# A fused adapter and transformer block: batch 2's up projection and batch 1's norm and transposes move ahead of parts of batch 0's q, k, v

### What is the reference?

```python
# adapter: the weights of each batch are generated from h_lang (B x 64)
dWd = ((h_lang @ Wdd.T + bdd) * 0.1).reshape(B, BN, D)      # B=8, BN=128, D=256
dWu = ((h_lang @ Wdu.T + bdu) * 0.1).reshape(B, D, BN)
down = relu(einsum('bld,bnd->bln', x, Wd + dWd) + bd)
x = x + einsum('bln,bdn->bld', down, Wu + dWu) + bu
# block: cond gives g1, b1, g2, b2, a1, a2 for each batch
t = silu(t_embd @ W_t1.T + b_t1) @ W_t2.T + b_t2
g1, b1, g2, b2, a1, a2 = split(silu(t + c_embd) @ W_c.T + b_c, 6)
h = layernorm(x) * g1 + b1
q, k, v = split(h @ W_qkv.T + b_qkv, 3)                     # 16 heads of 16
x = x + (softmax(q @ k.T / 4) @ v @ W_o.T + b_o) * a1
h = layernorm(x) * g2 + b2
out = x + (gelu(h @ W_f1.T + b_f1) @ W_f2.T + b_f2) * a2
```

### Which lines change?

On TensorE, up of batch 2 moves from behind `h1_transpose(1)` to ahead of `project_q_first`, and `project_v_first` moves behind `conditions_columns` and `h1_transpose(1)`. On VectorE, batch 1's statistics are cut in two: the sums stand ahead of the scale and shift of batch 0, the rest, and now the norm of batch 1, ahead of `q_low(0)`; `x1_sum(2)` stands ahead of `k_low(0)`. The last two delta additions (8 batches each) become four: both halves for batches 0 and 1, then both for batches 2 to 7; up of batch 2 waits for all four. On GpSimd, batch 1's 1/sqrt and `biased(2)` go ahead of `wqkv_low(2)`.

```diff
@@ gpsimd
             wqkv_low(1)
-            pool.wait_ge(w_hi, 3)
-            wqkv_low(2)
             rstd_front(1)
             pool.wait_ge(h1_ready, 2)
             biased(2)
+            pool.wait_ge(w_hi, 3)
+            wqkv_low(2)
@@ vector
-            def stats(b, x, ready, bn, bn_ready, mv, st_ready, ve, ve_ready):
+            def sums(b, x, ready, bn, bn_ready):
                 dve.wait_ge(ready, b + 1)
                 for t in range(TT):
                     last = dve.bn_stats(bn[:, t, :], x[:, t, :])
                 last.then_inc(bn_ready, 1)
+
+            def moments(b, bn, bn_ready, mv, st_ready, ve, ve_ready):
                 dve.wait_ge(bn_ready, b + 1)
                 for t in range(TT):
                     last = dve.bn_aggr(mv[:, t, :], bn[:, t, :])
                 last.then_inc(st_ready, 1)
                 dve.wait_ge(st_ready, b + 1)
                 dve.tensor_scalar(ve[:, :], mv[:, :, 1], EPS, None, ALU.add).then_inc(ve_ready, 1)
+
+            def stats(b, x, ready, bn, bn_ready, mv, st_ready, ve, ve_ready):
+                sums(b, x, ready, bn, bn_ready)
+                moments(b, bn, bn_ready, mv, st_ready, ve, ve_ready)
@@ vector
-            def add_delta_cols(c0, nc_, at_):
-                dve.scalar_tensor_tensor(w_ad[:, :, c0:c0 + nc_].rearrange("p b c -> p c b"),
-                                         at_.rearrange("p (c b) -> p c b", b=B), DELTA_SCALE,
-                                         base[:, c0:c0 + nc_].unsqueeze(2).to_broadcast([128, nc_, B]),
+            def add_delta_cols(c0, nc_, at_, b0=0, b1=B):
+                dve.scalar_tensor_tensor(w_ad[:, b0:b1, c0:c0 + nc_].rearrange("p b c -> p c b"),
+                                         at_.rearrange("p (c b) -> p c b", b=B)[:, :, b0:b1], DELTA_SCALE,
+                                         base[:, c0:c0 + nc_].unsqueeze(2).to_broadcast([128, nc_, b1 - b0]),
                                          ALU.mult, ALU.add).then_inc(delta_ready, 1)
@@ vector
-            add_delta_half(0)
-            add_delta_half(1)
+            add_delta_half(0, 0, 2)
+            add_delta_half(1, 0, 2)
+            add_delta_half(0, 2, B)
+            add_delta_half(1, 2, B)
             x1_sum(0)
             stats1(0)
             x1_sum(1)
             dve.wait_ge(pe_cond, 3)
             modulation(0, 4)
             norm1(0)
+            sums(1, X[:, 1], x1_ready, bn1, bns1_ready)
             dve.wait_ge(h1tr_done, 1)
             whole_of(h1T_f, (B_H1, M_BANKS[1]), 0, M_G1, M_B1, 1).then_inc(h1T_f_ready, 1)
             dve.wait_ge(h1T_f_ready, 1)
             dve.wait_ge(h1T_hi, 1)
             cut(h1T[0][1][:, :, :], h1T_f[:, :, :], h1T[0][0][:, :, :]).then_inc(h1T_lo, 1)
-            stats1(1)
+            moments(1, bn1, bns1_ready, mv1, st1_ready, ve1, ve1_ready)
+            norm1(1)
             q_low(0)
-            norm1(1)
+            x1_sum(2)
             k_low(0)
...
-                x1_sum(b + 2)
+                if b >= 1:
+                    x1_sum(b + 2)
                 stats1(b + 2)
@@ tensor
                 if b >= 1:
                     pe.wait_ge(x1_ready, b)
+                if b == 2:
+                    pe.wait_ge(delta_ready, NCHUNK // 2 + 3)
@@ tensor
             h1_transpose(0)
             down(3)
+            up(2)
             project_q_first()
             project_k_first()
-            project_v_first()
             conditions_columns()
             h1_transpose(1)
-            up(2)
+            project_v_first()
             conditions_rows()
```

More of the change, by code:

```diff
@@ L831, in add_delta, with add_delta_half @@
                 add_delta_cols(n * 64, 64, bank(2 + n % 2))
-            def add_delta_half(half):
+            def add_delta_half(half, b0, b1):
                 dve.wait_ge(deltaT_done, NCHUNK // 2 + half)
-                add_delta_cols((NCHUNK // 2 - 1) * 64 + 32 * half, 32, PS[:, 3 - half, 0:256])
+                add_delta_cols((NCHUNK // 2 - 1) * 64 + 32 * half, 32, PS[:, 3 - half, 0:256], b0, b1)
             def modulation(c0, at_):
```

### What did one profiled run look like?

One profiled execution on the slowest core, in us unless ns is written; L12 is line 12 of the kernel. 1 busy time (PEld: TensorE's weight loads), 2 busy tenths in 40 slices (PEclk: granted clock), 3 DMA queues, 4 the chain that ended last, 5 costly groups with the idle time before them and its releaser, 6 DMA issues.

```text
span 334.0 us, 6661 instructions
## 1 busy us (share of the span) xinstructions
PE 307.0 (92%) x2644; PEld 237.0 (71%) x2644; DVE 209.1 (63%) x418; ACT 207.5 (62%) x416; POOL 109.6 (33%) x100
## 2 busy tenths in 40 slices
PE   0698889979999899999999999999999999999996
PEld 0232237778879668769769769868977977967995
DVE  0032217676998876777686776787686787721852
ACT  0323024547666874779759759777777886886561
POOL 5000624555352450660440440331233233143220
PEclk9999999999999999999999999999999999999999
DMA  7999999959835325333043034024223201001010
GB/s 286 424 422 422 422 389 407 413 183 330 285 158 190 128 88 197 163 97 96 2 139 116 2 93 146 16 67 126 66 60 102 94 25 41 2 16 52 1 33 31
DMA packets 17743, 52.89 MB, mean 158 GB/s; under 512 B 2080, under 2 KB 4768, under 8 KB 14256
## 3 DMA queue, kind: packets, MB, share of 16 engines
q1 hardware_dynamic: 17712, 52.46, 42.9%
HBM read 41.82 MB, written 10.50 MB: 157 GB/s over the span
## 4 chain that ended last, share of the span: by engine, by line
PE 76%; DMA 8%; ACT 6%; DVE 6%; issue 2%; POOL 1%; SPq 1%; ACTq 0%; DVEq 0%; POOLq 0%
PE PS L958 36%; PE PS L1158 9%; PE PS L1140 7%; DMA ring<-wdelta_in 6%; PE PS L1116 5%; PE PS L1260 4%; PE PS L989 2%; DMA base<-base_in 2%; PE PS L982 2%; ACT h2T_hi L496 2%; PE PS L973 2%; PE PS L1168 2%; PE PS L996 1%; DVE negmax L784 1%; PE PS L1284 1%
## 5 line engine op out<-in xcount | busy, mean ns | idle before, releaser
L784 DVE TENSOR_REDUCE negmax<-PS 128x2 f32<-128x512 f32 x128 | 82.4, 685 | 15.3 <-PE PS L1116 12.5
L653 ACT ACTIVATE probs<-PS 128x512 f32<-128x512 f32 x128 | 69.6, 598 | 29.3 <-PE PS L1140 28.5
L371 POOL TENSOR_TENSOR rs<-ve,neghalf 128x2 f32<-128x2 f32 x16 | 13.8, 864 | 89.8 <-DVE ve L719 89.3
L958 PE MATMUL PS<-wf_hi,g_hi 128*128 128x256 f32 x128 | 38.8, 303 | 0.0
L958 PE MATMUL PS<-h2T_hi,wf_hi 128*128 128x256 f32 x124 | 38.2, 308 | 0.0
L1260 PE MATMUL PS<-ring,hbd 128*32 128x512 f32 x128 | 26.3, 697 | 10.7 <-DMA base<-base_in 10.1
L958 PE MATMUL PS<-wf_lo,g_hi 128*128 128x256 f32 x128 | 36.2, 283 | 0.0
L958 PE MATMUL PS<-wf_hi,g_lo 128*128 128x256 f32 x128 | 36.0, 282 | 0.0
L958 PE MATMUL PS<-h2T_lo,wf_hi 128*128 128x256 f32 x124 | 35.0, 282 | 0.0
L958 PE MATMUL PS<-h2T_hi,wf_lo 128*128 128x256 f32 x124 | 35.0, 282 | 0.0
L1158 PE MATMUL PS<-probs,v_all 128*32 128x256 f32 x512 | 34.3, 385 | 0.2 <-ACT probs L653 0.2
(11 more groups left out here) (140 smaller groups left out, 670.3 us busy)
## 6 DMA issues: line engine op xcount, KB each, us to landing
ring<-wdelta_in SPq DMA_DIRECT2D x15, 1024.0 KB, 17.1
qk_scr<-qk_parts SPq DMA_DIRECT2D x7, 1024.0 KB, 4.7
q_stack<-qk_scr SPq DMA_DIRECT2D x24, 256.0 KB, 3.2
k_stack<-qk_scr SPq DMA_DIRECT2D x24, 256.0 KB, 3.4
wf_f<-wf_in SPq DMA_DIRECT2D x2, 1024.0 KB, 13.3
a<-a_scr SPq DMA_DIRECT2D x8, 256.0 KB, 3.3
out<-X SPq DMA_DIRECT2D x7, 256.0 KB, 2.6
ring<-wdelta_in SPq DMA_DIRECT2D x2, 512.0 KB, 19.6
```

The source lines that it names most:

```text
L371: pool.tensor_tensor(rs[:, :], ve[:, :], neghalf[:, :], ALU.pow).then_inc(rs_ready, 1)
L653: act.activation(probs[s % 2][:, j].rearrange("p t q -> p (t q)"), bank(S_BANKS[n % 3]), ACT.Exp, scale=DH ** -0.5).then_inc(exp_done, 1)
L784: dve.tensor_reduce(negmax[:, :, r * NE * G + e * G + g], bank2(banks[n % len(banks)]), AX.X, ALU.max, negate=True).then_inc(sm_read, 1)
L958: m = pe.matmul(out_, lhs[a], rhs[c], start=first and i == 0 and a == c == 0, stop=last and i == n - 1 and a == 1, **kw)
```

### How fast was the old version?

| what | before |
|---|---|
| time, median of 3 (range) | 337.28 us (336.31 to 337.57) |
| the profiled execution: its own time, its span | 335.83 us, 334.0 us |
| granted TensorE clock, mean | 0.999 |
| busy in the span: PE, PEld, DVE, ACT, POOL | 307.0, 237.0, 209.1, 207.5, 109.6 us |
| PE busy in 60:66, 66:72, 72:78 | 6.00, 3.60, 5.87 us of 6.00 each |
| DVE, ACT, POOL busy in 66:72 | 4.08, 2.88, 3.38 us |
| DMA share and GB/s in 60:66, 66:72 | 1.02 and 411, 0.44 and 162 |
| the last two delta additions on DVE (line 824, 128x256 each) | start 49.50, together 1.05 us |
| up of batch 0 on PE (line 982) | starts 50.61 |

### What was predicted before the run?

TensorE was taken as busy nearly throughout, its 2.40 us hole ended by a chain from batch 1's transposes. Transposes 0.9 us sooner plus 0.1 for split deltas made 1.0 us, giving 336.3 us, 8 in 10 between 335.0 and 337.6.

### What happened to the run time?

Change in run time: -0.73%.

The changed kernel takes 334.63 us (median of 4 runs, 334.52 to 334.81); the kernel before takes 337.31 us in the same comparison (336.31 to 337.57). The ratio is 0.9927, with a 95% interval of 0.9906 to 0.9947: 2.7 us faster. The profiled executions differ by less: 335.83 us with a span of 334.0 us before, 334.81 us with a span of 333.0 us after. So the traces show 1.0 us. Of the other 1.7 us, 1.5 lie with the kernel before, whose traced execution took 335.83 us against a median of 337.31, and 0.2 with the changed kernel, whose traced execution is the slowest of its four.

A forecast was written before the change was run, and what follows sets the result against it.

The forecast's parts named there:

- The chain that ends the hole: Before batch 2's transposes: the 2.40 us hole ends by a chain from batch 1's transposes over ScalarE, GpSimd and VectorE's norm.
- The sum of the order: On TensorE: transposes gain 0.9 us net from moving v and up, split deltas add 0.1 us; sum 1.0 us.
- the split deltas: At up of batch 0: freed from an addition ended at 50.55 us, but down of batch 1 stands ahead; 0.1 us gained.
- the small hole ahead of q: On TensorE, 57.00 to 57.33 us, between down of batch 3 and q: up of batch 2 goes partly into it.
- Up of batch 2: On TensorE, moved ahead of q: takes 0.87 us, partly in a small hole, so q is delayed 0.54 us net.
- The rival with the condition's weights: At the condition's matmuls, wanted 0.9 us sooner: 1 MB of weights lands late, TensorE waits, 338.5 us; no separate chance given.
- The rival with 1/sqrt: On GpSimd: batch 2's 1/sqrt runs without the low part ahead, the whole hole goes, 334.9 us; no separate chance given.
- Behind it TensorE is packed and carries the gain on to the end: 336.3 us: On TensorE behind the hole: no further idle absorbs the 1.0 us gain, so the kernel ends at 336.3 us.

### Why was the prediction wrong?

The change made the kernel 2.7 us faster (337.31 to 334.63 us), and two things make it up. The larger is TensorE's clock, about 1.5 us: the median of before lies so far above its traced execution, and the same 1.5 us was lost in its second trace. In most executions the kernel before ran part of batch 2's front at half clock, shortly behind a hole of 2.40 us in TensorE's work, and with the hole at 1.69 us that was seen no more. The other is order, 1.0 us between the two traced spans: v of batch 0 no longer stands ahead of batch 1's transposes on TensorE. The 0.2 us that are left are what the changed kernel's traced execution lies above its median. The forecast was 336.3 us, 335.0 to 337.6; it had the order and not the clock.

- **The chain that ends the hole.** It was said that batch 2's transposes wait on a chain from batch 1's transposes over ScalarE, GpSimd's low part, and 1/sqrt behind it in GpSimd's order. That held, with one thing left out: before, batch 2's variance was ready at 67.47 us, 0.02 behind the low part's end, so 1/sqrt waited for both. With the early up it was ready 1.5 us ahead of the low part's end. With v put back ahead of batch 1's transposes, and GpSimd's order with it, batch 2's came 1.43 us later and the time was 336.94 us, ratio 1.0001 against before.
- **The sum of the order.** Minus 1.44 for v, plus 0.54 for up of batch 2, minus 0.1 for the split deltas was to bring 1.0 us. Measured from the first down on, up of batch 0 came 0.10 us earlier (2.39 us instead of 2.49), batch 1's transposes 0.97 us (14.34 instead of 15.31) and batch 2's 1.13 us (19.90 instead of 21.03). The span fell by 1.0 us. That this is just the forecast is in part luck, as two small terms that weren't in the sum nearly cancel: the first down, and all behind it, 0.09 us later in the traced execution, and the chain between the two transposes 0.16 us shorter (5.56 us instead of 5.72), nearly all of it between the low part's start and the 1/sqrt's. The hole shrank to 1.69 us, not to 1.5: the forecast took the whole 0.9 us off it, but 0.33 of these are the small hole ahead of q (57.00 to 57.33 us) that up was to fill, so by its own terms about 1.8 was left, and the shorter chain took 0.16 more. Over more executions the order may be worth somewhat more: the median span of the changed kernel is 332.85 us, that of the 15 shorter ones of 52 of the kernel before 334.1. The split deltas were not tried alone.
- **Up of batch 2.** It was counted as a cost of 0.54 us. It is one: put back behind batch 1's transposes, it brought these 0.63 us forward and batch 2's 0.36, as 1/sqrt then waited for batch 2's variance; the time was 334.74 us, as with the change.
- **The rival with the condition's weights.** It was said that they might land too late for columns started 0.9 us sooner. They had landed: the columns followed k at 60.84 us without a wait.
- **The rival with 1/sqrt.** Had batch 2's 1/sqrt gone ahead of GpSimd's low part, the whole hole would have closed, for 334.9 us. The measured 334.63 us is near that number, but not by that way: 1/sqrt started at 66.52 us, right behind the low part, and 1.69 us of the hole stayed.
- **The step that failed: "Behind it TensorE is packed and carries the gain on to the end: 336.3 us".** It took 1.0 us off the median as if the median were the traced execution. The trace of before is of an execution of 335.83 us, 1.45 under the median of 337.28, and its granted clock was 1.00 through the front. The typical execution is another: the spans of 52 more executions of the unchanged kernel fall into a lower group of 15 (333.9 to 334.8 us) and an upper one of 37 (335.4 to 337.0 us), and traced once more, in the upper group, it had a span of 335.4 us instead of 334.0, a granted clock of 0.59 and 0.56 in 70:72 and 72:74, and 8.03 us from batch 2's transposes to batch 3's instead of 6.54. So the hole cost its 2.40 us and in most executions another 1.5 behind it. Filled with 16 dummy matmuls, in the order of before, it gave 336.05 us instead of 337.42, though batch 2's work started no sooner, counted from the first down.
- **What the change does to the fall.** All four spans of the changed kernel lie at 332.7 to 333.0 us, and the six with up put back, with a hole of 1.10 us, at 332.4 to 333.6 without a step. If each execution of the changed kernel had before's chance of 15 in 52 to stay in the lower group, four of four would come out about once in 144 times ((15/52)^4 = 0.007). Lengthened to 2.35 us again in the changed order, the hole brought the upper group back, 1.5 us higher, in 4 of 10 executions. The clock itself was read only in the profiled executions; that the other spans of the upper groups are falls is inferred from the step of their size, and the lengthened hole has no trace with a fall.

Left open is what share of executions falls. Behind 2.40 us in the order of before it was 37 of 52, behind 2.35 us in the changed order 4 of 10, behind 3.12 us with v and GpSimd's order put back 5 of 10, and with v alone put back 4 of 6. Length alone doesn't order these, and six or ten executions are few. Nor was v moved alone in the kernel before, so how much of the 1.0 us needs the new order on VectorE and GpSimd beside it is not shown.

### What carries over to other kernels?

When the profiled execution is well under the median (here 335.83 against 337.28 us, with spans of one kernel in two groups), the trace shows the rarer case: before an effect is sized, a second trace of the other group should be had. A hole in TensorE's work is to be priced as its length plus what the clock may lose behind it, here 2.40 plus 1.5 us; so an order that shortens a hole can bring more than the time by which it shrank, and dummy matmuls are a cheap test of that part. And of work that stands in order ahead of a chain's first step, what no one yet needs goes behind it (v, 1.44 us), with the other engines' orders looked at too: v put back on TensorE alone found its weights 1.66 us late on GpSimd.

### What did the runs show of the hardware that was not expected?

The clock's fall needn't stand where TensorE is idle. In the second trace of the unchanged kernel it was 1.00 in 68:70, while TensorE worked again from 69.03, and fell in 70:72 in the middle of full work; by 74:76 it was back at 1.00, and that front lost 1.49 us. With v alone put back, TensorE was idle from 68.34 to 71.46 us, and the clock was at 0.82 in 70:71, so it fell inside the hole; it stood at 0.50 from 72 to 76, and that front lost 2.74 us (9.28 instead of 6.54).

VectorE's variance of one batch, a 128x2 instruction, took 0.17 us when GpSimd was idle (at 64.87 in the changed kernel). Beside a 128x512 low part on GpSimd it took 0.70 us (66.77 to 67.47 before, the low part 66.18 to 67.45) and 1.26 us (58.16 to 59.42 in the changed kernel, the low part 58.11 to 59.39), each time to within 0.03 us of the low part's end. Why it is held until then no run here shows.

A low clock where TensorE waits for loads cost little in most traces. In the changed kernel's own trace the granted clock was 0.83 in 10:20, and the first down still started at 48.21, where it started at 48.12 with the clock at 1.00 before. With a low clock in 10:30 it started at 47.90 to 48.27 in three traces and at 48.77 in that with the dummy matmuls. Without one it started at 47.98 to 48.21 in four. Why the one is late is not known. Hence the mean clock of a span doesn't tell the groups apart: 0.995 stands beside spans of 333.0 and of 335.8 us, and what counts is the stretch in which the clock is low.
